# Attention and mixture-of-experts kernel: the tail's products reordered, experts of the last two batches dealt to other banks and engines

## The diff under test

The last values product moves from slot 3 to slot 0 of body 8. Batch 6's e0 and e1 go into body 7 (slots 51 and 57), its e2 and e3 to slots 7, 13, 17 and 20 of body 8; all experts taken from body 7 on, other than the last batch's, go to ring D and are weighed by VectorE, so that GpSimd's mix leaves out its multiplication for them and runs in the new order POOL_LATE, POOL_LAST. The last batch's eight halves stand from slot 35 on in seven banks of both rings, and its sums are one loop of 24 steps at the program's end. Warm-up matmuls in the tail go from 10 to 8, and the last xn2 is made one slot later.

```diff
-WARM_FIRST, WARM_LAST = 40, 10
+WARM_FIRST, WARM_LAST = 40, 8
-LAST_BODY = {"e1a": 1, "e1b": 1, "e2a": 2, "e2b": 2, "e3a": 17, "e3b": 17}
-
-LAST_BATCH = {"e1b": "e2a", "e2a": "e3a", "e2b": "e1b", "e3a": "e2b"}
+SOON = {"e0a": 51, "e0b": 51, "e1a": 57, "e1b": 57}
+LAST_BODY = {"e2a": 7, "e2b": 13, "e3a": 17, "e3b": 20}
+
+LAST_BATCH = ("e0a", "e0b", "e1a", "e2a", "e3a", "e1b", "e2b", "e3b")
+LAST_AT = 35
+POOL_LATE = ("split1", "x_bias", "mix1", "split2", "norm2", "split3", "mix2", "mix3", "mix0", "late1")
+POOL_LAST = ("x_bias", "late2", "norm2", "late3", "mix0")
...
-        def ring_of(name, b):
+        def ring_of(name, b, body):
             if b == B - 1 and name[0] == "e":
-                return "A" if name[1] == "0" else "D"
-            if b == B - 2 and name == "e3a":
-                return "A"
+                return "A" if name in ("e0a", "e0b", "e2b", "e3b") else "D"
+            if body >= B - 1 and name[0] == "e":
+                return "D"
...
                 if 0 <= b < B:
                     sync.wait_ge(mixed, MIX_STEPS * (QT * b + (1 if b == B - 1 else QT)))
                     if b == B - 1:
-                        d_taken(sync, "e3b", b)
+                        for t in range(1, QT):
+                            sync.wait_ge(last_mixed[t], NE)
...
+                if (f"e{t}b", b) in a_at:
+                    raw = slice(4 if (f"e{t}a", b) in d_at else 0, NE)
...
+                    steps = 1
+                else:
+                    steps = 2
                 pool.tensor_tensor(sum4[:, :, :], prod[:, t % 2, 0:4, :], prod[:, t % 2, 4:8, :], ALU.add)\
-                    .then_inc(mixed, 1)
+                    .then_inc(mixed, steps)
...
-            def last_sums(half):
+            def last_sums():
...
+                for e in range(NE):
                     for t in range(1, QT):
-                        at = d_at[f"e{t}{'ab'[half]}", b]
-                        bank = d_bank[at % ND]
-                        if e % 4 == 0:
-                            dve.wait_ge(d_filled, at + 1)
-                            if half:
-                                d_taken(dve, f"e{t}a", b)
-                        else:
-                            dve.wait_ge(last_mixed[t], 3 * half + e % 4)
+                        name = f"e{t}{'ab'[e // 4]}"
+                        if e % 4 == 0 and (name, b) in a_at:
+                            a_made(dve, name, b)
+                        elif e % 4 == 0:
+                            d_made(dve, name, b)
+                        if e > 0:
+                            dve.wait_ge(last_mixed[t], e)
+                        V.scalar_tensor_tensor(
+                            out=y[:, t, :], in0=e_tile(name, b)[:, P * (e % 4):P * (e % 4) + P],
+                            scalar=combine_w[:, b % 2, t, e:e + 1],
+                            in1=y[:, t, :] if e else x1[:, b % 2, t, :], op0=ALU.mult, op1=ALU.add)\
+                            .then_inc(last_mixed[t], 1)
...
+                        if s == VAR2_AT + 1 and b == B - 1:
                             dve.wait_ge(dve_centred, 2)
...
+            last_sums()
...
-                    if s % 4 == PV_PHASE:
+                    if s % 4 == (PV_PHASE if body < B else 0):
```

More of the change, by code:

```diff
@@ L73, in build, with place_of, summed_last @@
     BODIES = range(-2, B + 2)
-    def slot_of(body, slot, name):
-        return {-1: FIRST_BODY, B: LAST_BODY}.get(body, {}).get(name, slot)
+    def place_of(slot, name, b, lag):
+        if b == B - 1 and name[0] == "e":
+            return B, LAST_AT + LAST_BATCH.index(name)
+        if b == B - 2 and name in SOON:
+            return B - 1, SOON[name]
+        if b == B - 2 and name in LAST_BODY:
+            return B, LAST_BODY[name]
+        return b - lag, FIRST_BODY.get(name, slot) if b - lag == -1 else slot
+    placed = [(place_of(slot, name, b, lag), name, b) for slot, name, lag, _ in TASKS for b in range(B)]
     def tasks_at(body, s):
-        return [(LAST_BATCH.get(name, name) if body + lag == B - 1 else name, body + lag)
-                for slot, name, lag, _ in TASKS if slot_of(body, slot, name) == s and 0 <= body + lag < B]
+        return [(name, b) for place, name, b in placed if place == (body, s)]
+    def summed_last(name, b):
+        return b == B - 1 and name[0] == "e" and name[1] != "0"
     def maxima_at(body, s):
@@ L112, in ring_places @@
                 for name, b in tasks_at(body, s):
-                    place = a_place if ring_of(name, b) == "A" else d_place
+                    place = a_place if ring_of(name, b, body) == "A" else d_place
                     place[name, b] = len(place)
@@ L443, in mix @@
                 pool.wait_ge(gate, GATE_STEPS * (b + 1))
[L444 to L448, removed]
+                if (f"e{t}b", b) in a_at:
+                    raw = slice(4 if (f"e{t}a", b) in d_at else 0, NE)
+                    four = [P, raw.stop - raw.start, P]
+                    pool.tensor_tensor(prod[:, t % 2, raw, :], prod[:, t % 2, raw, :],
+                                       combine_w[:, b % 2, t, raw].unsqueeze(2).to_broadcast(four),
+                                       ALU.mult).then_inc(mixed, 1)
+                    pool.wait_ge(mixed, n + 1)
+                    steps = 1
+                else:
+                    steps = 2
                 pool.tensor_tensor(sum4[:, :, :], prod[:, t % 2, 0:4, :], prod[:, t % 2, 4:8, :], ALU.add)\
-                    .then_inc(mixed, 1)
+                    .then_inc(mixed, steps)
                 pool.wait_ge(mixed, n + 2)
@@ L484, in _ @@
             for body in BODIES[1:]:
-                for name in POOL_FIRST if body == -1 else POOL_ORDER:
+                for name in {-1: POOL_FIRST, B - 1: POOL_LATE, B: POOL_LAST}.get(body, POOL_ORDER):
                     if name == "biases" and body == 0:
@@ L518, in _ @@
                     b = body - 1 if name == "mix0" else body - 2
-                    if name == "mix0" and 0 <= b < B or name in ("mix1", "mix2", "mix3") and 0 <= b < B - 1:
+                    if name == "mix0" and 0 <= b < B or name in ("mix1", "mix2", "mix3") and 0 <= b < B - 2:
                         mix(b, int(name[-1]))
+                    if name.startswith("late"):
+                        mix(B - 2, int(name[-1]))
         @block.scalar
@@ L580, in _ @@
                     for name, b in tasks_at(body, s):
-                        if (name, b) in a_at:
+                        if (name, b) in a_at and not summed_last(name, b):
                             take_task(b, name)
@@ L677, in take_task @@
                                     ALU.mult).then_inc(d_done, 1)
-            def last_sums(half):
+            def last_sums():
                 b = B - 1
-                for e in range(4 * half, 4 * half + 4):
+                dve.wait_ge(y_free, 16 * b)
+                dve.wait_ge(gate, GATE_STEPS * B)
+                for e in range(NE):
                     for t in range(1, QT):
-                        at = d_at[f"e{t}{'ab'[half]}", b]
-                        bank = d_bank[at % ND]
-                        if e % 4 == 0:
-                            dve.wait_ge(d_filled, at + 1)
-                            if half:
-                                d_taken(dve, f"e{t}a", b)
-                        else:
-                            dve.wait_ge(last_mixed[t], 3 * half + e % 4)
[L692 to L695, removed]
+                        name = f"e{t}{'ab'[e // 4]}"
[10 more added lines that the diff above has]
+                            .then_inc(last_mixed[t], 1)
             def wide(v):
@@ L804, in _ @@
                     for name, b in tasks_at(body, s):
[L805 to L810, removed]
+                        if (name, b) in d_at and not summed_last(name, b):
                             take_task(b, name)
```

## The program it belongs to

```python
x = x + attention(layernorm(x))        # x: (8, 512, 128) f32, 16 heads of 8, softmax over 512 keys
xn = layernorm(x)
gate_probs = softmax(xn @ gate_w.T + gate_b)            # 10 columns, 8 of them real experts
weights, selected = top_k(gate_probs, 2)                # null experts get weight 0, the rest is renormalised
combine_w = one_hot(selected) * norm_w                  # (tokens, 8)
expert_out = einsum('td,edh->teh', xn, expert_w) + expert_b
x = x + einsum('te,teh->th', combine_w, expert_out)
```

## Baseline

| | |
|---|---|
| time, median of 3 | 519.14 us (517.89 to 519.4) |
| the profiled execution's own time, and its span | 519.42 us, 517.6 us |
| busy: PE, DVE, ACT, POOL | 460.5, 421.2, 335.8, 275.7 us |
| L675, an expert half weighed on VectorE | 689 ns |
| L534, an expert half copied by ScalarE | 585 ns |
| L445, GpSimd's weighing of four experts | 1099 ns |
| 450 to 470 us: PE busy, DVE busy | 17.76, 8.83 of 20 us |
| 485 to 500 us: granted clock of PE | 1.00 |
| 505 to 510, 510 to 517.6 us: granted clock of PE | 0.60, 0.72 |

### Profiler output for the unedited kernel

One profiled execution on the slowest core, in us unless ns is written; L12 is line 12 of the kernel. 1 busy time (PEld: TensorE's weight loads), 2 busy tenths in 40 slices (PEclk: granted clock), 3 DMA queues, 4 the chain that ended last, 5 costly groups with the idle time before them and its releaser, 6 DMA issues.

```text
span 517.6 us, 8435 instructions
## 1 busy us (share of the span) xinstructions
PE 460.5 (89%) x2782; PEld 147.5 (29%) x2802; DVE 421.2 (81%) x914; ACT 335.8 (65%) x643; POOL 275.7 (53%) x417
## 2 busy tenths in 40 slices
PE   6489988999999989999999999998999999988773
PEld 5122222322233222322243223332232223222331
DVE  6899799979898988979797988988799978950365
ACT  3036788778677767777677677767676667776210
POOL 7659521380287167653678068654643167233773
PEclk9577999999999999999999999999999999999996
DMA  7301101200120002100220002100220000000000
GB/s 253 118 27 64 38 1 43 87 5 3 40 81 13 3 18 76 61 1 3 72 75 6 2 24 76 54 2 1 79 73 3 3 22 3 3 2 22 1 20 20
DMA packets 19491, 19.38 MB, mean 37 GB/s; under 512 B 3828, under 2 KB 17012, under 8 KB 19448
## 3 DMA queue, kind: packets, MB, share of 16 engines
q1 hardware_dynamic: 18648, 18.19, 10.6%
q10 hardware_dynamic: 800, 0.66, 0.4%
HBM read 3.23 MB, written 2.10 MB: 10 GB/s over the span
## 4 chain that ended last, share of the span: by engine, by line
PE 68%; ACT 12%; DVE 10%; POOL 5%; issue 5%; DMA 1%; DVEq 0%; POOLq 0%; ACTq 0%
PE pv_bank L860 22%; PE a_bank L836 17%; ACT probs L571 9%; PE d_bank L919 6%; DVE neg_max L637 5%; PE a_bank L919 5%; PE d_bank L847 5%; PE a_bank L886 3%; PE d_bank L915 2%; PE d_bank L890 2%; PE d_bank L906 1%; ACT qk_full L557 1%; PE d_bank L896 1%; PE a_bank L921 1%; PE a_bank L911 1%
## 5 line engine op out<-in xcount | busy, mean ns | idle before, releaser
L637 DVE TENSOR_REDUCE neg_max<-d_bank 128x1 f32<-128x512 f32 x512 | 326.4, 680 | 42.3 <-PE d_bank L847 40.9
L571 ACT ACTIVATE probs<-a_bank 128x512 f32<-128x512 f32 x512 | 275.1, 598 | 84.4 <-PE a_bank L836 83.8
L836 PE MATMUL a_bank<-q_rows,k_rows 64*128 64x512 bf16 x512 | 168.3, 388 | 25.0 <-ACT probs L571 8.5
L847 PE MATMUL d_bank<-k_rows,q_rows 64*128 64x512 bf16 x512 | 172.9, 395 | 9.8 <-DMA k_rows<-qk_parts 7.7
L860 PE MATMUL pv_bank<-probs,v_ones 128*32 128x512 f32 x1024 | 137.3, 608 | 0.0
L836 PEld LDWEIGHTS a_bank<-q_rows,k_rows 64*128 64x128 bf16 x512 | 38.3, 94 | 189.0 <-ACT probs L571 112.8
L419 POOL TENSOR_TENSOR max_parts<-neg_max,zeros 128x16 bf16<-128x16 f32 x32 | 7.0, 220 | 128.2 <-DVE neg_max L637 128.2
L445 POOL TENSOR_TENSOR prod<-prod,combine_w 128x512 f32<-128x512 f32 (+1 forms) x29 | 31.9, 1099 | 49.5 <-issue 47.3
L847 PEld LDWEIGHTS d_bank<-k_rows,q_rows 64*128 64x128 bf16 x512 | 38.2, 94 | 26.8 <-DVE neg_max L637 17.4
L919 PE MATMUL d_bank<-w_exp,xn_t 128*128 128x512 f32 x66 | 38.2, 663 | 5.1 <-DVE y L692 5.1
L675 DVE TENSOR_TENSOR prod<-d_bank,combine_w 128x512 f32<-128x512 f32 x27 | 18.6, 689 | 29.0 <-PE d_bank L921 14.2
(11 more groups left out here) (117 smaller groups left out, 457.5 us busy)
## 6 DMA issues: line engine op xcount, KB each, us to landing
q_rows<-qk_parts SPq DMA_DIRECT2D x96, 64.0 KB, 2.0
k_rows<-qk_parts SPq DMA_DIRECT2D x86, 64.0 KB, 2.1
x_all<-x SPq DMA_DIRECT2D x8, 256.0 KB, 5.6
layer_out<-y SPq DMA_DIRECT2D x8, 256.0 KB, 2.0
k_rows<-qk_parts ACTq DMA_DIRECT2D x10, 64.0 KB, 2.1
w_exp<-experts SPq DMA_DIRECT2D x1, 512.0 KB
q_rows<-max_rows SPq DMA_DIRECT2D x32, 16.0 KB
q_rows<-zero_rows SPq DMA_DIRECT2D x6, 64.0 KB
```

The lines of the kernel that those rows point to most:

```text
L571: act.activation(probs[:, a % NPROBS, :], a_tile("st", a)[:, :], ACT.Exp).then_inc(a_done, 1)
L637: V.reduce_max(neg_max[:, n % 2, t, c:c + 1], d_tile("s", u)[:, :], AX_X, negate=True)\
L836: T_.matmul(a_tile("st", a)[:, :], k_rows[b % 2][strip, pair, keys], q_rows[b % 2][strip, pair, :], start=True, stop=True).then_inc(a_fill ...
L847: T_.matmul(d_tile("s", u)[:, :], q_rows[b % 2][strip, pair, queries], k_rows[b % 2][strip, pair, :], start=True, stop=True).then_inc(d_fi ...
```

## Forecast, written ahead of the run

The prediction took a chain through all engines, none full, to set the end of the last 45 us. Sums ending 9.3 us earlier, less 0.5 us for weighing, gave 510.3 us, range 507.5 to 513.5.

## Timing with the edit

New time over old: 0.9868, so faster.

The changed kernel takes 512.34 us (median of 4 runs, 511.7 to 513.35) against 518.51 us for the kernel before (4 runs, 517.66 to 519.4): ratio 0.9868, interval 0.9834 to 0.9902, faster by some 6 us. The profiled execution took 513.35 us, with a span of 511.5 us.

A forecast was written before the change was run, and what follows sets the result against it.

The forecast's parts named there:

- the forecast side: Whole kernel: faster by over 0.3%, given a chance of 0.95.
- The product: Last values product, after the last exp: starts at 479.3 in place of 482.77, 3.5 us gained.
- The norm: From last values product to norm: PE's extra work and VectorE's wait cost about 1.7 us; norm ends near 491.8.
- The gate: From norm's end to weights: GpSimd's mixes over beforehand, chain about 3 us shorter, weights near 499.2 instead of 504.1.
- The sums: Last batch's sums: seven banks filled during the gate at full clock, 24 steps take 6.4 us, end near 505.8.
- The strongest way to slower: VectorE waits on a late GpSimd mix, PE's clock drops, eight halves cost 2.3 us each: about 521 us; slower's chance 0.02.
- VectorE's extra weighing: In body 7, where VectorE is loaded: its added weighing takes 0.5 us off the gain.

## Afterwards

### Why the time lay in the range though one step failed

**The main cause.** The kernel became faster (512.34 us against 518.51, ratio 0.9868, interval 0.9834 to 0.9902) because batch 6's experts no longer stand in the last batch's way. With this deal (batch 6's experts placed earlier or between the tail's steps, weighed by VectorE, GpSimd's mixes without their multiplication and in a new order), the last batch's sums left in four banks and two groups, the kernel took 514.3 us (ratio 0.9896); with the last batch's part alone it took 516.79 us (ratio 0.9953); with the values product moved alone, 519.97 us (ratio 1.0014, interval 0.999 to 1.0039). The deal acts in three places. The last values product starts 0.05 us after the last exp in place of 5.47 us, and its result is taken at once, as no expert's copy stands ahead of it on ScalarE. GpSimd's mixes are shorter and done at 494.97 in place of 502.99, so that batch 6's store, which held the sums until 505.04, is issued 8 us earlier. And the last gate takes 4.06 us in place of 7.92 us, as only the end of the last mix, until 494.97, still runs beside it. The price was 2.75 us more until the last exp, of which about 0.5 us lay ahead of the changed work. The seven banks and the one loop for the last sums add the rest, 1.3 us in the traces.

Little of the gate's gain reached the end. From the logits on, the changed kernel's chain of waits goes through PE's slow halves until 506.33. By an estimate, a gate of 7.92 us would have put the weights at 502.84 us; the 24 sums, which take 6.3 us where nothing holds them (the kernel with the last batch's part alone), would then have ended near 509.2 us in place of 509.04 us. With the clock kept at 2.4 GHz, where the sums ended at 506.24 us, the same gate would have cost about 3 us.

**The time, 510.3 forecast and 512.34 measured.** It lies in the range, 507.5 to 513.5, and on the forecast side. The gain was 6.2 us in place of the forecast 8.8 us.

**The product, forecast at 479.3.** It started at 480.10. The forecast let PE's gaps hide 1.3 us of the 3.3 us of expert halves put ahead of the last scores; they hid about 1 us, and another 0.5 us was lost ahead of the changed work. That nothing stands between exp and product was true, but the move of the product to the front had no part in it: moved alone it gained nothing, and beside the deal it leaves every engine's order as it is.

**The norm, forecast to end at 491.8.** It ended at 491.69, but by luck, as two misses cancel: the product was 0.8 us later than forecast, and the experts between the steps cost 0.78 us in place of 1.7.

**The gate, forecast about 3 us shorter.** From the logits to the weights it was 3.86 us shorter. The forecast counted from the norm's end, and from there it was 3.24 us, as the logits came 0.62 us later at the slow clock. The weights came at 498.98 against 499.2 forecast. The reason stands: with the idle stretches of PE filled and GpSimd's late mixes moved back behind the norm, so that one of them ran during the gate, the gate went from 4.12 to 5.82 us (the kernel's time stayed, 510.28 us against 510.1). Each slow step of VectorE, one with two operands in SBUF, ended right behind a GpSimd instruction. In the kernel before, five steps of 0.49 to 1.82 us end so, in place of 0.20 us each (the longest from 498.01 to 499.83, beside GpSimd's from 497.87 to 499.77); they make up 3.7 of the 3.86 us. By the Trainium skill, page "SBUF — State Buffer", section on SBUF's two separate sides, VectorE's instructions with two SBUF inputs and GpSimd's that read SBUF contend for a shared pair of ports, which one of them holds for its whole instruction. The trace agrees: in the kernel with the mix moved back, the reduction at 495.98, a step with one input, took 0.20 us beside a busy GpSimd.

**The sums, forecast to start at 499.2 and to end at 505.8.** This is the step that failed. (499.2 and 6.4 us add up to 505.6; the 0.2 us changes nothing here.) It said that PE fills seven banks during the gate at full clock. PE's clock was at 1.2 GHz from about 493.5 to 500.3, the logits and the first three halves cost 3.5 us more, the sums started at 501.10, 2.12 us after the weights, waited for PE again between their steps, and ended at 509.04. I had read the clock of 1.00 in 485 to 500 us of the kernel before as if it would stay with the work. But that kernel keeps PE at warm-ups until 0.4 us before the last norm's transposes; in the changed one they end at 490.06 and PE then stands idle until 491.84. With seven more warm-ups the fall came 1.3 us later and lasted half as long in the trace; the time was 509.9 us. With every idle stretch over 0.3 us between the last scores and the experts filled, the clock held, and the tail from the last exp to the last sum took 25.62 us in place of 28.99; the time was 510.1 us. The strongest way to slower that the prediction named had a fallen clock in it; that half came true, for three halves of the eight, while the wait on GpSimd's mixes did not.

**VectorE's extra weighing, forecast to cost 0.5 us.** No run separates it.

**What stays open.** That idleness in the tail lowers the clock rests on one trace for each kernel. The medians say about 2 us for filling it, with intervals that overlap (0.977 to 0.9858 against 0.9834 to 0.9902), though the four executions of each kernel lie apart: 509.74 to 510.56 us at a mean granted clock of 0.973 to 0.976, against 511.7 to 513.35 us at 0.968 to 0.971. Idleness alone does not settle it. The kernel before and the kernel with the last batch's part alone have the same idle stretches of PE between product and projection, 1.02 and 1.00 us; the first kept its clock there, and in the second it fell at 487.8. So whether it falls differs from kernel to kernel or from execution to execution, and no run tells which. Nor does a run have the changed kernel with the ten warm-ups of before, so what the two that it leaves out cost is not shown.

### What to carry to other kernels

At a kernel's end, look at who stands in front of the chain in each engine's own order: moving one link earlier (the product at 478.06 in place of 482.77) gained nothing while the engine that takes it was held by another batch's work; moving that work, together with the product, gained 5 us. Small VectorE steps on two SBUF operands should not run beside GpSimd work: the same gate took 7.92 and 4.06 us. Such a gain shows only where the gate is what the next step waits for. And when a tail is made shorter, its warm-up matmuls must be measured again, as new idle time on PE can cost the next matmuls half their speed, here 3.4 us in the traces and 2.2 us in the medians.

### What the runs showed of the hardware

- With PE 80% busy (3.98 of 5 us in 490 to 495 us, idle stretches of 0.26 and 0.77 us), the clock still fell near 494.7 (in the kernel with 15 warm-ups in the tail). In the kernel before, idle stretches of 1.02, 1.00 and 0.77 us between 483.8 and 487.9 were not followed by a fall, while with only the product moved, with stretches of 1.31, 1.00 and 0.77 us, it fell at about 488.5. With only the last batch's part of the change, it fell at 487.8, behind stretches of 1.02 and 1.00 us as in the kernel before. So a like tail can keep or lose the clock. By the Trainium skill, page "TensorE: Matmul & The Clock Gate", part 1 on the clock gate, the gate follows how busy PE has been recently; the run with no idle stretch over 0.3 us, where the clock held, agrees.
- The last sums, with one operand in PSUM and one in SBUF, did not slow beside a busy GpSimd: ten took 2.67 us in 503.40 to 506.07, while GpSimd worked from 500.16 to 505.28.
